# Turning the sums of a graph attention layer with plain transpositions, and taking the last feature from row sums

## The edit

The matmul with `turn` becomes four plain transpositions for each group, with the identity, whose 128 columns hold the 127 features and the denominator. The denominator is read from column 127. The division and addition of x (`add_residual`) runs on 127 features and also writes their row sum (`accum_out`). For each group VectorE sums its rows of x (`sum_x`, at tile 54 of the same group), and a new small operation (`last_feature`) writes feature 127 of y as the row sum of x less the row sum of the other 127. The statistics move back by one tile. The three operations that built `turn` go.

```diff
-            nc.vector.tensor_copy(turn[:, 0:FD], ident[:, 0:FD])
-            nc.vector.tensor_scalar(turn[:, FD:D], ident[:, FD:D], 1.0, None, ALU.subtract)
-            nc.vector.tensor_copy(turn[:, D:D + 1], ident[:, FD:D]).then_inc(turn_ready, 1)
...
-                                        turned_tiles[:, tiles[0] // 2:(tiles[-1] + 1) // 2, :, D], TINY, None,
+                                        turned_tiles[:, tiles[0] // 2:(tiles[-1] + 1) // 2, :, FD], TINY, None,
...
                 for a in tiles_of(p):
-                    last = nc.vector.scalar_tensor_tensor(out=y[:, a, :], in0=turned_tiles[:, a // 2, a % 2, 0:D],
-                                                          scalar=rden[:, a:a + 1], in1=x_sb[:, g, a, :],
-                                                          op0=ALU.mult, op1=ALU.add)
-                last.then_inc(y_ready, 1)
+                    last = nc.vector.scalar_tensor_tensor(out=y[:, a, 0:FD], in0=turned_tiles[:, a // 2, a % 2, 0:FD],
+                                                          scalar=rden[:, a:a + 1], in1=x_sb[:, g, a, 0:FD],
+                                                          op0=ALU.mult, op1=ALU.add, accum_out=y_sum[:, a:a + 1])
+                last.then_inc(y_most_ready, 1)
+
+            def sum_x(g):
+                nc.vector.tensor_reduce(x_sum[:, g, :], x_sb[:, g, :, :], AX.X, ALU.add).then_inc(x_sum_ready, 1)
+
+            def last_feature(p):
+                g = group_of(p)
+                dve.wait_ge(x_sum_ready, g + 1)
+                dve.wait_ge(y_most_ready, p + 1)
+                nc.vector.tensor_tensor(y[:, span_of(p), FD], x_sum[:, g, span_of(p)], y_sum[:, span_of(p)],
+                                        ALU.subtract).then_inc(y_ready, 1)
...
+                elif t == 54:
+                    sum_x(g)
 
                 elif g > 0 and t == 20:
                     clear_denominators(g - 1)
...
                 elif g > 0 and t == 23:
+                    last_feature(g - 1)
+                elif g > 0 and t == 24:
                     row_stats(g - 1)
-                elif g > 0 and t == 24:
+                elif g > 0 and t == 25:
                     row_variances(g - 1)
...
                 add_residual(p)
+                last_feature(p)
                 row_stats(p)
...
                 for a in tiles_of(p):
-                    last = nc.tensor.matmul(turned_tiles[:, a // 2, a % 2, 0:D + 1], ht[:, a * P:(a + 1) * P],
-                                            turn[:, :], start=True, stop=True)
+                    last = nc.tensor.transpose(turned_tiles[:, a // 2, a % 2, 0:P], ht[:, a * P:(a + 1) * P], ident[:, :])
                 last.then_inc(turned_ready, 1)
```

More of the change, by code:

```diff
@@ L97, in gat_resnorm_kernel @@
         ident = sb("ident", [P, P], fp32)
-        turn = sb("turn", [P, D + 1], fp32)
+        x_sum = sb("x_sum", [P, NG, K], fp32)
+        y_sum = sb("y_sum", [P, K], fp32)
         w_sb = sb("w_sb", [P, D], fp32)
@@ L183, in gat_resnorm_kernel @@
         eye_ready = sem("eye_ready")
-        turn_ready = sem("turn_ready")
+        x_sum_ready = sem("x_sum_ready")
+        y_most_ready = sem("y_most_ready")
         consts_ready = sem("consts_ready")
@@ L928, in turn_sums @@
                 else:
-                    pe.wait_ge(turn_ready, 1)
                     pe.wait_ge(wh_taken, FIRST)
```

## The program it belongs to

```python
Wh = x @ W
e_src = Wh @ a[:d_out]
e_dst = Wh @ a[d_out:]
e = leaky_relu(e_src[:, None] + e_dst[None, :], 0.2)
mask = (adj > 0) | eye(N)
e = where(mask, e, NEG_INF)
alpha = softmax(e, axis=1)
h = alpha @ Wh
out = layernorm(x + h, axis=-1)      # eps 1e-5, no weights
```

## The kernel as it stood

| | before |
|---|---|
| time, median of 3 (lowest to highest) | 957.28 us (956.2 to 957.49) |
| the profiled execution's own time | 956.4 us |
| its span | 954.6 us |
| TensorE matmuls busy | 927.9 us (97%) |
| VectorE busy | 911.5 us (95%) |
| ScalarE busy | 510.2 us (53%) |
| granted TensorE clock, mean | 0.994 |
| chain that ended last, TensorE's share | 92% |

### Profiler output for the unedited kernel

One profiled execution on the slowest core, in us unless ns is written; L12 is line 12 of the kernel. 1 busy time (PEld: TensorE's weight loads), 2 busy tenths in 40 slices (PEclk: granted clock), 3 DMA queues, 4 the chain that ended last, 5 costly groups with the idle time before them and its releaser, 6 DMA issues.

```text
span 954.6 us, 8412 instructions
## 1 busy us (share of the span) xinstructions
PE 927.9 (97%) x2516; PEld 454.0 (48%) x2516; DVE 911.5 (95%) x1625; ACT 510.2 (53%) x248; POOL 72.0 (8%) x113
## 2 busy tenths in 40 slices
PE   7789999999999999999999999999999999999994
PEld 7534444444444444444444444444444444444883
DVE  3899999999999999999999999999999999999992
ACT  2665475564737555473755546375554637555421
POOL 3620000000000000000000000000000000000000
PEclk9999999999999999999999999999999999999998
DMA  9999999999999999999999999999999999999600
GB/s 261 323 348 349 343 261 344 268 351 298 321 339 278 347 270 351 283 321 337 270 347 266 351 286 322 335 275 347 258 350 287 320 339 271 345 258 350 202 11 15
DMA packets 276485, 281.64 MB, mean 295 GB/s; under 512 B 10080, under 2 KB 272672, under 8 KB 276432
## 3 DMA queue, kind: packets, MB, share of 16 engines
q1 hardware_dynamic: 136640, 136.46, 50.0%
q10 hardware_dynamic: 136192, 135.55, 49.4%
q0 software_dynamic: 3600, 9.02, 2.8%
HBM read 276.76 MB, written 4.23 MB: 294 GB/s over the span
## 4 chain that ended last, share of the span: by engine, by line
PE 92%; DVE 3%; DMA 2%; issue 1%; SPq 1%; ACT 0%; ACTq 0%; POOLq 0%; POOL 0%; DVEq 0%
PE acc L907 85%; PE acc L916 3%; PE proj L916 3%; DMA adj_sb<-in_adj_dram 2%; DVE pt L665 2%; PE turned L933 1%; SPq L286 1%; DVE mask_t L638 0%; DVE whv L588 0%; ACTq L298 0%; PE proj L866 0%; DVE mask_t L644 0%; ACT o_sb L506 0%; SPq L303 0%; DVE rho L612 0%
## 5 line engine op out<-in xcount | busy, mean ns | idle before, releaser
L907 PE MATMUL acc<-pt,whv 128*128 128x512 f32 x1920 | 831.5, 594 | 5.4 <-DVE pt L665 5.4
L665 DVE SCALAR_TENSOR_TENSOR pt<-rho,q,mask_t 128x512 f32<-128x512 f32 x1024 | 709.8, 754 | 7.5 <-PE acc L907 6.5
L907 PEld LDWEIGHTS acc<-pt,whv 128*128 128x128 f32 x1920 | 362.6, 190 | 462.2 <-issue 363.5
L440 ACT ACTIVATE mask_sb<-adj_sb 128x4096 uint8<-128x4096 int32 x127 | 456.0, 3610 | 160.7 <-DVE mask_t L638 127.9
L638 DVE STREAM_TRANSPOSE mask_t<-mask_sb 128x512 uint32<-128x512 uint32 x256 | 183.0, 715 | 0.0
L498 ACT ACTIVATE std<-mv,eps_sb 128x4 f32<-128x4 f32 (+1 forms) x17 | 5.1, 297 | 188.5 <-DVE mv L700 188.5
L401 POOL DMA_DIRECT2D out_dram<-o_sb x60 | 29.7, 501 | 526.5 <-ACT o_sb L506 526.3
L506 ACT ACTIVATE o_sb<-y,shift,rstd 128x128 f32<-128x128 f32 x63 | 26.1, 483 | 21.4 <-DVE shift L710 21.4
L916 PE MATMUL proj<-pt,whv 128*128 128x256 f32 x128 | 37.1, 379 | 0.0
L916 PE MATMUL acc<-pt,whv 128*128 128x256 f32 x128 | 36.9, 379 | 0.0
L394 POOL DMA_DIRECT2D rho<-rho_dram x15 | 8.6, 573 | 272.7 <-DVE pt L665 267.7
(11 more groups left out here) (80 smaller groups left out, 122.8 us busy)
## 6 DMA issues: line engine op xcount, KB each, us to landing
adj_sb<-in_adj_dram ACTq DMA_DIRECT2D x256, 512.0 KB, 13.8
adj_sb<-in_adj_dram SPq DMA_DIRECT2D x256, 512.0 KB, 13.1
rho<-rho_dram POOLq DMA_DIRECT2D x15, 256.0 KB, 6.3
out_dram<-o_sb POOLq DMA_DIRECT2D x60, 64.0 KB, 5.3
x_sb<-in_x_dram SPq DMA_DIRECT2D x16, 128.0 KB, 11.1
x_sb<-in_x_dram ACTq DMA_DIRECT2D x8, 128.0 KB, 9.6
x_sb<-in_x_dram POOLq DMA_DIRECT2D x8, 128.0 KB, 8.6
a_row<-in_L_gnn_a_dram ACTq DMA_DIRECT2D x1, 128.0 KB, 4.7
```

Source lines behind the costliest of these rows:

```text
L440: nc.scalar.activation(words, bits, ACT.Relu, scale=MASK_SCALE).then_inc(mask_ready, 1)
L665: nc.vector.scalar_tensor_tensor(out=pt[:, n % PR, :], in0=rho[:, g % 2, :], scalar=q[:, t:t + 1], in1=mask_bytes[w % MT][:, :, k], op0=AL ...
L907: nc.tensor.matmul(acc[g % 2][:, :], whv[:, t, 0:D], pt[:, n % PR, :], start=t == 0, stop=t == RT - 1).then_inc(pt_used, 1)
```

## Forecast, written ahead of the run

The prediction moved the bound from TensorE to VectorE: 12.4 us added against 7.2 us of room ends its numerators 5.2 us later, the first half's sums 1.7 us later; with 0.3 us in the finish, 2.0 us more: 959.3 us (956.6 to 962.5).

## Timing with the edit

About level: a run takes 0.15% less time than it did.

The changed kernel takes 954.82 us (median of 22, 953.47 to 956.87), the kernel before 956.20 us (median of 22): the ratio is 0.9985, 95% interval 0.9978 to 0.9991. It is 1.4 us (0.15%) faster, clear of the noise; the forecast of 959.3 us, and its lower bound of 956.6 us, lay above it. The profiled execution took 954.2 us, its span is 952.4 us (954.6 before), so the two profiled executions are 2.2 us apart. Six of the 33 executions of the kernel before that ran beside the later experiments lasted 981 to 1062 us; the comparisons leave them out.

A forecast was written before the change was run, and what follows sets the result against it.

The forecast's parts named there:

- TensorE would gain some 0.45 us in each turning: On TensorE's path: a turning's 0.89 us about halves with four transpositions, some 0.45 us in each of 15 groups, 6.7 us.
- VectorE would be full, never wait again and become the bound: Between 110 and 933 us: added work exceeds VectorE's room, so it never waits and the bound moves there from TensorE.
- the balance of added work against room on VectorE: On VectorE: 12.4 us added against 7.2 us of room, so its numerators end 5.2 us later, at about 937.7 us.
- The room: VectorE's waits for TensorE to free a buffer, 110 to 933 us: 6.5 + 0.7 = 7.2 us in all.
- The added work: On VectorE: reductions 9.4 us, last feature 1.2 us and accumulator reads 1.8 us, together 12.4 us.
- The reduction's 0.59 us: On VectorE: each 128x512 reduction of x holds it 0.59 us, 16 times, 9.4 us.
- the last feature: Small VectorE operation for each group: some 0.08 us, 15 times, 1.2 us.
- the accumulator reads: On VectorE, for 60 row sums: at most 0.08 us each, mostly overlapped, taken as 0.03, 1.8 us (0 to 4.8).
- the first half's sums: Near the end: they finish some 0.5 us behind VectorE's numerators, at 938.2 us against 936.5 before, 1.7 us later.
- the statement that nothing of what TensorE saves would be seen: Whole run: with the bound moved to VectorE, TensorE's saving of 6.7 us on its own path is not seen.
- The finish: Finish of the two halves: two small dependent operations more, some matmul time less, about 0.3 us more.
- The other way that the prediction named: VectorE adds at most 8 us, TensorE stays ahead, 954.5 us; faster by over 0.2% was given 0.09.

## Afterwards

### Why the prediction was wrong: the mechanism was right, VectorE's balance was not

The main cause of the outcome: the change moves the bound from TensorE, which needed 55.83 us for a group of 512 rows, to VectorE, which now needs 55.68 us; only that small difference is gained. The medians are 1.4 us apart (954.82 against 956.20 us), the profiled executions 2.2 us, which is about 15 groups at 0.15 us. The parts of these 2.2 us are larger than that and partly cancel: the first turning came 0.67 us earlier (109.30 against 109.97 us), the fourteen steps from it to the fifteenth took 3.07 us less (778.55 against 781.62), and from there to the copy of the first half's sums it took 1.40 us more (46.41 against 45.01), since TensorE now waits for the last numerators; the finish behind that copy is about as long as before. Three runs show the bound: with the transpositions alone (and a quarter of the loads of adj left out, so that they could not interfere) the groups were 55.37 us apart and the time was 949.03 us; the changed kernel with the same loads left out took 955.05 us; and with each reduction of x made twice the changed kernel took 964.82 us, 10.0 us more for 16 x 0.59 = 9.4 us of added work.

Point by point:

- That TensorE would gain some 0.45 us in each turning was right: 0.89 us became 0.44 us.
- That VectorE would be full, never wait again and become the bound was right: no wait of it is left between 110 and 933 us, and TensorE's weight loads now wait for the numerators (up to 0.80 us before one, where 0.24 is their own pace).
- The step that failed was the balance of added work against room on VectorE: 12.4 us against 7.2 us, so that its numerators would end 5.2 us later. They ended 0.84 us later (933.41 against 932.57 us). Three terms make up the 4.4 us between them.
- The room was put too small by 2.2 us. It was taken from the list of waits. It can be read in a second way, from the distance between the same operation of two groups. In the timeline of the kernel before, the denominators of the second, third, tenth and eleventh group, and the numerators of four tiles early and late:

```profile
172.03 0.13 DVE L672 TENSOR_SCALAR den<-turned 128x4 f32<-128x4 f32 x1
...
227.02 0.12 DVE L672 TENSOR_SCALAR den<-turned 128x4 f32<-128x4 f32 x1
...
235.70 2.71 DVE L665 SCALAR_TENSOR_TENSOR pt<-rho,q,mask_t 128x512 f32<-128x512 f32 x4
...
381.93 2.89 DVE L665 SCALAR_TENSOR_TENSOR pt<-rho,q,mask_t 128x512 f32<-128x512 f32 x4
...
616.42 0.12 DVE L672 TENSOR_SCALAR den<-turned 128x4 f32<-128x4 f32 x1
...
672.25 0.12 DVE L672 TENSOR_SCALAR den<-turned 128x4 f32<-128x4 f32 x1
```

  Early on, while it still runs ahead into the ten buffers between the engines, VectorE needs 54.99 us for a group; later, held by TensorE, it takes 55.83. From the first of these denominators (117.04 us) to the fifteenth (895.61 us) it took 778.6 us. Fourteen steps at 54.99 us are 769.1 us, with one of them 0.72 us shorter, as the sixth step is in the changed kernel (54.96 us instead of 55.68) and with the transpositions alone (54.26 instead of 54.98). So VectorE waited 9.4 us and not 7.2. The 2.2 us between them is a difference, not a row; where it lies is seen in the numerators, four of which read 2.89 us later on instead of 2.71, with no gap in front of them.
- The added work was 10.9 us, not 12.4. In the changed kernel the denominators are 55.68 us apart, 0.69 more than VectorE's 54.99; 15 such groups, and 0.59 us for the first group's reduction, are 10.9 us. The reduction's 0.59 us was right; the last feature cost 0.07 us and not 0.08, and the accumulator reads 0.01 us each and not 0.03. By these rows a group is 0.71 us (0.59 + 0.07 + 0.05), close to the 0.69 measured.
- The numerators began 0.68 us earlier (35.41 against 36.09 us). The prediction put this at nothing. The three operations that built the matrix for turning are gone from that stretch: the seven other runs without them began between 35.26 and 35.67 us, the one other run with them, which differs from the changed kernel in nothing else so early, at 36.01 us. How they hold up the start isn't shown.
- These three, 2.2 + 1.5 + 0.7 us, are the miss at the end of VectorE's numerators. One run bears the new balance out: with VectorE's added work put into the kernel before, the numerators began as late as before (36.01 us) and ended 1.7 us later (934.24 against 932.57 us), near the 10.9 - 9.4 = 1.5 us of the new balance and far from 5.2.
- With VectorE only 0.84 us later, the first half's sums were ready 2.3 us earlier than before, because until then they had waited for TensorE's queue of matmuls. So the statement that nothing of what TensorE saves would be seen was wrong: a part of it, the part that VectorE leaves, is seen.
- The finish was to cost 0.3 us more. From the copy of the first half's sums to the last store's issue it took 10.0 us against 9.9: the shorter turnings pay for most of the two small operations. With VectorE's added work put into the kernel before, where the turnings stay long, it took 10.5 us, and that run was 1.3 us slower (ratio 1.0014, 1.0004 to 1.0024) though its groups kept TensorE's 55.82 us.
- Of the 4.5 us between the forecast and the time, 1.1 us is the starting point: the 2.0 us were added to 957.28 us, the median of three executions, where the median of 22 is 956.20 us.
- The other way that the prediction named, VectorE adding no more than 8 us and TensorE staying ahead, for 954.5 us, came near the time by luck: VectorE added 10.9 us and did not leave TensorE ahead.

On the accumulator: the Trainium skill's page "VectorE: DVE Perf Modes", section "Two Vector instructions with no wait between them", says that an operation which also writes out its accumulator is two instructions, the operation and a read. The trace agrees: there are 64 read rows of 79 ns, and all but some 0.01 us of each is hidden, since the next division starts at the same moment as the read.

### What to carry to other kernels

Where two engines are as near each other as here (54.99 and 55.83 us a group in the kernel before), read each one's own need from the distance between the same operation of two rounds, taken where the engine isn't held, add to each what the change adds, and compare the needs; the sum of the listed waits was a quarter short (7.2 of 9.4 us). Moving work from the fuller engine to the other gains at most the difference between the old bound and the new one: here 0.45 us was taken from TensorE, 0.69 us was put on VectorE, and 0.15 us a group was left. Price a small operation by the start of the next one, not by its own duration: the last feature's row reads 0.15 us, and the next operation starts 0.07 us after its start.

### What the runs showed of the hardware beyond that

The loads of adj are a third limit close by. With the transpositions alone, at 55.37 us a group, the kernel reads 16.8 MB (512 x 8192 x 4 bytes) in that time, 303 GB/s. ScalarE, which turns adj into the mask, came to wait for the loads after some 300 us; between 740 and 800 us the DMA engines moved 253 GB/s (314 between 332 and 443 us), no less busy, and the run took 1031 to 1055 us in all four executions. Without the reductions of x, at the same first pace, it took 1010 to 1031 us in all four. The changed kernel, at 301 GB/s, had no such wait in its profile, and its 22 executions took 953.5 to 956.9 us.

Between 440 and 495 us of the changed kernel the DMA engines moved 345 to 347 GB/s in six of the eleven stretches of 5 us, and 189 to 242 between 455 and 470 us, just after VectorE's work on the finished group. ScalarE, which issues half of these loads, had just waited 13.0 us for the group's statistics, and between 444.0 and 457.5 us no load was issued from its queue; no run tests whether that is the reason. The Trainium skill's page "DMA: Bandwidth & Descriptors", section "Where 436 GB/s comes from", gives about 358 GB/s for one core's share of the memory. The trace agrees in that its steady stretches lie just under it; a single stretch of 5 us behind the slow ones reads 363.

Why the loads grow slower once they are late wasn't settled, nor whether the pace brings it on. Against the pace alone speaks that ScalarE waited 26.9 us for loads in the kernel before, at 55.83 us a group, and not at all in the changed kernel, at 55.68; and these two runs with late loads were made on another chip than the two in which a quarter of the loads was left out and the pace held. Loads to half as many partitions did not help: with the transpositions alone and every second load bringing 256 KB to 16 partitions, these landed in 20.1 us (on the queue of SyncE), and the 512 KB to 32 partitions beside them in 17.8, against 13.8 in the changed kernel.
